# A new order of the work within a slot on TensorE, ScalarE, VectorE and GpSimd, in a pipelined window-attention kernel

**Profile.** One profiled execution on the slowest core, in us unless ns is written; L12 is line 12 of the kernel. 1 busy time (PEld: TensorE's weight loads), 2 busy tenths in 40 slices (PEclk: granted clock), 3 DMA queues, 4 the chain that ended last, 5 costly groups with the idle time before them and its releaser, 6 DMA issues.

```text
span 3611.2 us, 146776 instructions
## 1 busy us (share of the span) xinstructions
PE 3276.2 (91%) x60544; PEld 2706.7 (75%) x60544; DVE 2786.7 (77%) x4882; ACT 2404.7 (67%) x4705; POOL 2280.6 (63%) x2522
## 2 busy tenths in 40 slices
PE   3899999999999999999999999999999999999997
PEld 2777777777777777777777777777777777777775
DVE  4778778778787787787787787877877877777773
ACT  2566666666666666666667666666666676766664
POOL 3566666666666666666666666666666666666653
PEclk9999999999999999999999999999999999999995
DMA  3323333333333333333333333333333333332220
GB/s 78 85 73 84 77 79 82 81 78 81 82 77 79 87 75 80 85 77 79 86 74 80 84 78 79 85 77 79 84 81 78 82 81 77 81 85 65 70 56 23
DMA packets 385692, 280.19 MB, mean 78 GB/s; under 512 B 261927, under 2 KB 384904, under 8 KB 385032
## 3 DMA queue, kind: packets, MB, share of 16 engines
q1 hardware_dynamic: 385032, 270.81, 30.6%
HBM read 39.35 MB, written 38.54 MB: 22 GB/s over the span
## 4 chain that ended last, share of the span: by engine, by line
PE 38%; DVE 31%; issue 17%; SPq 8%; ACT 5%; DVEq 1%; POOL 0%; DMA 0%; ACTq 0%; POOLq 0%
DVE T L808 6%; PE pS L454 6%; PE pO L481 5%; PE pM L504 5%; DVE MX L815 5%; SPq L317 4%; PE pP L466 4%; PE pM L566 4%; PE pM L555 4%; DVE O L845 4%; DVE X L857 3%; PE pM L494 3%; SPq L325 3%; DVE numt L900 3%; DVE pM L887 3%
## 5 line engine op out<-in xcount | busy, mean ns | idle before, releaser
L1036 POOL TENSOR_TENSOR T<-T,MX 128x588 f32<-128x588 f32 x1024 | 1213.7, 1185 | 1231.5 <-DVE MX L815 1231.5
L808 DVE TENSOR_TENSOR T<-pS,table 128x588 f32<-128x588 f32 x1024 | 784.1, 766 | 540.6 <-PE pS L454 535.3
L481 PE MATMUL pO<-V,P 128*49 128x18 f32 x24576 | 723.4, 197 | 134.3 <-DVE O L845 134.1
L481 PEld LDWEIGHTS pO<-V,P 128*49 128x49 f32 x24576 | 693.4, 126 | 173.3 <-issue 129.3
L466 PE MATMUL pP<-K,T 113*128 113x113 f32 x6144 | 793.3, 265 | 1.1 <-ACT P L656 0.6
L815 DVE TENSOR_REDUCE MX<-T 128x12 f32<-128x588 f32 x1024 | 768.7, 751 | 2.1
L656 ACT ACTIVATE P<-pP 128x588 f32<-128x588 f32 x1024 | 675.8, 660 | 127.3 <-PE pP L466 94.3
L466 PEld LDWEIGHTS pP<-K,T 113*128 113x128 f32 x6144 | 622.3, 141 | 17.9 <-issue 1.1
L454 PE MATMUL pS<-KE,QS 128*64 128x196 bf16 (+1 forms) x8192 | 474.4, 234 | 15.9 <-DMA KE<-KS 14.9
L646 ACT ACTIVATE V<-pM 49x384 f32<-49x384 f32 x512 | 264.6, 517 | 317.2 <-PE pM L436 310.1
L454 PEld LDWEIGHTS pS<-KE,QS 128*64 128x64 bf16 x8192 | 290.4, 109 | 235.4 <-issue 164.3
(11 more groups left out here) (94 smaller groups left out, 5960.2 us busy)
## 6 DMA issues: line engine op xcount, KB each, us to landing
KE<-KS SPq DMA_DIRECT2D x512, 147.0 KB
KS<-knh SPq DMA_DIRECT2D x768, 49.0 KB, 2.0
QS<-qnh SPq DMA_DIRECT2D x768, 49.0 KB
out<-tok_out SPq DMA_DIRECT2D x384, 84.0 KB
tok_in<-x SPq DMA_DIRECT2D x224, 84.0 KB
KS<-knl SPq DMA_DIRECT2D x384, 49.0 KB, 2.0
QS<-qnl SPq DMA_DIRECT2D x384, 49.0 KB
tok_in<-x SPq DMA_DIRECT2D x224, 63.0 KB
```

The source lines that it names most:

```text
L481: mm = pe.matmul(pO[64 * w:64 * w + L, col:col + VC], P32[j % 3][:, 2 * h + w, :], V[U % 2][:, 2 * p + w, h, :, :], start=True, stop=True)
L808: dve.tensor_tensor(T[j % 4][:, :, 0:L].rearrange("p (b h) k -> p b h k", b=2), pS[:, :, 0:HALF].rearrange("p b (h k) -> p b h k", k=L), t ...
L1036: pool.tensor_tensor(t, t, MX[j % 4][:, :].unsqueeze(2).broadcast_to([128, HEADS, L]), ALU.subtract).then_inc(shifted, 1)
```

**Timings so far.**

| what | value |
|---|---|
| time, median of 3 runs | 3611.63 us (3610.34 to 3615.45) |
| the profiled execution, its own time | 3613.01 us |
| its span in the profile | 3611.2 us |
| TensorE (PE) busy | 3276.2 us, 91% of the span |
| VectorE (DVE) busy | 2786.7 us, 77% |
| ScalarE (ACT) busy | 2404.7 us, 67% |
| GpSimd (POOL) busy | 2280.6 us, 63% |
| granted TensorE clock | 0.986 of full speed |
| table added to the scores (DVE L808), mean of one | 0.766 us |
| maximum (DVE L815) | 0.751 us |
| exponentials (ACT L656) | 0.660 us |
| shift by the maximum (POOL L1036) | 1.185 us |

**Task.**

```
x = x + window_attention(group_norm(x))     # shifted 7x7 windows, 12 heads of 8
x = x + box_ratio(group_norm(x))            # box sums of width 5 along W, of width 20 along C

window_attention: qkv = xw @ qkv_w.T + qkv_b         (49 tokens a window, 64 windows an image)
                  attn = softmax(q k^T / sqrt(8) + bias + mask);  out = (attn v) @ proj_w.T + proj_b
box_ratio:        s = box5(x); num = box20(s * s); d = box20(box5(x * x)) * count
                  num / d, NaN replaced by 1
```

**Change tried.** Nothing is computed in another way. In each engine's loop the pieces of a slot stand in another order: TensorE does `times_v` ahead of `scores` and `turn_o` near the end; ScalarE does `invert` and `keep_o` ahead of `exponentials`; VectorE does `add_residual`, `invert_sums`, `divide_o`, the ratio and `result` ahead of `add_bias`; GpSimd does its pieces in another order too. Some pieces move to other slots (`HIGH_AT`, `LOW_AT`, `STAGE_AT`, `Y_AT` to `SQ_AT`, and `BOX_SQ_AT`, which is new). `scale_boxes` now comes before `scale_squares`, and two waits follow from that.

```diff
@@ -41,13 +41,13 @@
 
 
 
-LOAD_AT, FILL_AT, STATS_AT, HIGH_AT, LOW_AT = -78, -50, -49, -27, -27
+LOAD_AT, FILL_AT, STATS_AT, HIGH_AT, LOW_AT = -78, -50, -49, -29, -23
 QK_AT, V_AT, O_AT, TURN_O_AT, PROJ_AT, X1_AT, X1_STATS_AT = -15, 0, 6, 7, 8, 9, 11
-STAGE_AT = -10
+STAGE_AT = -13
 
 QK_AHEAD, X_AHEAD = (1 - QK_AT) // 4, (2 - FILL_AT) // 4
-Y_AT, PAIR_AT, FOUR_AT, BOX_AT = 45, 46, 47, 48
-SQ_AT, DEEP_AT, WIDE_AT, RATIO_AT, OUT_AT, STORE_AT = 49, 50, 51, 52, 53, 54
+Y_AT, PAIR_AT, FOUR_AT, BOX_AT, BOX_SQ_AT = 44, 44, 45, 46, 50
+SQ_AT, DEEP_AT, WIDE_AT, RATIO_AT, OUT_AT, STORE_AT = 47, 50, 51, 52, 53, 54
 
 NORM1 = dict(aggr=-21, mean=-20, dev=-20, var=-19, root=-19, scale=-18, weights=-16, high=-16, fold=-15)
 NORM2 = dict(aggr=39, mean=40, dev=40, var=41, root=41, scale=42)
@@ -579,37 +579,37 @@
             pe.wait_ge(consts_in, 16 * 5)
             pe.wait_ge(dve_fills, len(scores_operands) + 1)
             for s in range(FIRST_SLOT, END_SLOT + 1):
+                wait_for_statistics(s)
+                for j in steps(s - 3):
+                    times_v(j)
                 for j in steps(s + 1):
                     scores(j)
-                for j in steps(s - 3):
-                    times_v(j)
-                wait_for_statistics(s)
                 for U in units(s, V_AT):
                     values(U)
+                for j in steps(s - 1):
+                    turn_scores(j)
                 for U in units(s, FILL_AT):
                     turn_x(U)
-                for U in units(s, TURN_O_AT):
-                    turn_o(U)
-                for j in steps(s - 1):
-                    turn_scores(j)
-                for G in groups(s, RATIO_AT):
-                    turn_x1(G)
+                for G in groups(s, DEEP_AT):
+                    deep_squares(G)
                 for U in units(s, PROJ_AT):
                     project_o(U)
-                for U in units(s, QK_AT):
-                    qk(U)
-                for G in groups(s, DEEP_AT):
-                    deep_squares(G)
+                for m in images(s, NORM1["weights"]):
+                    norm_weights(m)
                 for G in groups(s, WIDE_AT):
                     wide_squares(G)
                     deep_y(G)
+                for G in groups(s, RATIO_AT):
+                    turn_x1(G)
+                for U in units(s, TURN_O_AT):
+                    turn_o(U)
+                for U in units(s, QK_AT):
+                    qk(U)
                 for which, at in enumerate((NORM1, NORM2)):
                     for m in images(s, at["mean"]):
                         norm_mean(m, which)
                     for m in images(s, at["var"]):
                         norm_variance(m, which)
-                for m in images(s, NORM1["weights"]):
-                    norm_weights(m)
 
 
         @block.scalar
@@ -757,6 +757,7 @@
                 act.wait_ge(den_made, G + 1)
                 if G:
                     act.wait_ge(numt_made, G)
+                    act.wait_ge(dent_made, G)
                 act.activation(rd[:, :], bankB[0:ROWS2, 0:TILES * C], ACT.Ln, bias=tiny[0:ROWS2, 0:1]
                                ).then_inc(ln_made, 1)
                 act.wait_ge(ln_made, G + 1)
@@ -765,26 +766,28 @@
             act.wait_ge(ones_ended, 1)
             act.wait_ge(dve_setup, 3)
             for s in range(FIRST_SLOT, END_SLOT + 1):
+                for G in groups(s, BOX_SQ_AT):
+                    square_box(G)
                 for U in units(s, V_AT):
                     keep_v(U)
-                for G in groups(s, SQ_AT):
-                    square(G)
+                for G in groups(s, WIDE_AT):
+                    invert(G)
+                for U in units(s, TURN_O_AT):
+                    keep_o(U)
+                for j in steps(s - 1):
+                    exponentials(j)
                 for G in groups(s, Y_AT):
                     normalise(G)
                 for U in units(s, FILL_AT):
                     keep_x(U)
-                for U in units(s, TURN_O_AT):
-                    keep_o(U)
-                for j in steps(s - 1):
-                    exponentials(j)
+                for G in groups(s, DEEP_AT):
+                    keep_squares(G)
+                for m in images(s, NORM1["high"]):
+                    high_weights(m)
+                for G in groups(s, SQ_AT):
+                    square(G)
                 for U in units(s, QK_AT):
                     high_qk(U)
-                for G in groups(s, BOX_AT):
-                    square_box(G)
-                for G in groups(s, DEEP_AT):
-                    keep_squares(G)
-                for G in groups(s, WIDE_AT):
-                    invert(G)
                 for which, at in enumerate((NORM1, NORM2)):
                     for m in images(s, at["dev"]):
                         norm_deviation(m, which)
@@ -792,8 +795,6 @@
                         norm_root(m, which)
                     for m in images(s, at["scale"]):
                         norm_scale(m, which)
-                for m in images(s, NORM1["high"]):
-                    high_weights(m)
 
 
         @block.vector
@@ -889,6 +890,7 @@
 
             def scale_boxes(G):
                 dve.wait_ge(num_made, G + 1)
+                dve.wait_ge(rd_made, G + 1)
                 if G:
                     dve.wait_ge(out_made, G)
                 dve.scalar_tensor_tensor(out=numt[:, :], in0=bankC[0:ROWS2, 0:TILES * C], scalar=TINY,
@@ -944,39 +946,40 @@
             for s in range(FIRST_SLOT, END_SLOT + 1):
                 if s == -2:
                     make_tables()
+                for U in units(s, X1_AT):
+                    add_residual(U)
                 for m in images(s, NORM1["fold"]):
                     fold(m)
+                for U in units(s, O_AT):
+                    invert_sums(U)
+                for G in groups(s, RATIO_AT):
+                    scale_boxes(G)
+                    scale_squares(G)
+                    ratio(G)
+                for G in groups(s, OUT_AT):
+                    result(G)
+                for U in units(s, O_AT):
+                    divide_o(U)
                 for j in steps(s + 1):
                     add_bias(j)
-                for G in groups(s, RATIO_AT):
-                    scale_squares(G)
-                    scale_boxes(G)
-                    ratio(G)
-                for U in units(s, X1_AT):
-                    add_residual(U)
-                for G in groups(s, OUT_AT):
-                    result(G)
-                for U in units(s, QK_AT + 1):
-                    low_k(U)
                 for U in units(s, STATS_AT):
                     stats_of_x(U)
-                for j in steps(s + 1):
-                    maximum(j)
-                for U in units(s, QK_AT):
-                    low_q(U)
-                for U in units(s, O_AT):
-                    invert_sums(U)
-                    divide_o(U)
                 for U in units(s, X1_AT):
                     if U % UNITS == UNITS - 1:
                         stats_of_x1(U)
+                for j in steps(s + 1):
+                    maximum(j)
                 for U in units(s, X1_STATS_AT):
                     if U % UNITS < UNITS - 1:
                         stats_of_x1(U)
+                for U in units(s, QK_AT + 1):
+                    low_k(U)
+                for U in units(s, QK_AT):
+                    low_q(U)
+                for m in images(s, NORM2["aggr"]):
+                    norm_mean(m, 1)
                 for m in images(s, NORM1["aggr"]):
                     norm_mean(m, 0)
-                for m in images(s, NORM2["aggr"]):
-                    norm_mean(m, 1)
 
 
         @block.gpsimd
@@ -1048,22 +1051,22 @@
             for s in range(FIRST_SLOT, END_SLOT + 1):
                 for G in groups(s, BOX_AT):
                     box(G)
+                for U in units(s, X1_AT + 1):
+                    if U % UNITS == UNITS - 1:
+                        wrap(U)
                 for j in steps(s + 1):
                     shift(j)
+                for U in units(s, X1_STATS_AT + 1):
+                    if U % UNITS < UNITS - 1:
+                        wrap(U)
+                for U in units(s, LOW_AT):
+                    low_x(U)
+                for U in units(s, HIGH_AT):
+                    high_x(U)
                 for G in groups(s, PAIR_AT):
                     pairs_of_y(G)
                 for G in groups(s, FOUR_AT):
                     fours_of_y(G)
-                for U in units(s, HIGH_AT):
-                    high_x(U)
-                for U in units(s, LOW_AT):
-                    low_x(U)
-                for U in units(s, X1_STATS_AT + 1):
-                    if U % UNITS < UNITS - 1:
-                        wrap(U)
-                for U in units(s, X1_AT + 1):
-                    if U % UNITS == UNITS - 1:
-                        wrap(U)
 
 
 # ---- launch: one core
```

**Forecast.** The prediction took TensorE, 91% busy, as the bound. Removing its three waits for VectorE, 0.95 x 256 = 244 us, gave 3367 us; with possible drain savings and small returning stalls named, it forecast 3375 us, between 3300 and 3490.

**Outcome.** Change in run time: -5.4%.

The changed kernel took 3418.49 us (median of 4 runs, 3416.45 to 3419.36) against 3610.99 us before: a ratio of 0.9464, 95% interval 0.9448 to 0.9481, so it takes 5.4% less time. The profiled execution took 3419.36 us with a span of 3417.1 us.

The account below looks back on a forecast made before the run.

Parts of the forecast that it names:

- The three waits, 244 us: TensorE's waits for VectorE's divided output, residual and ratio: all gone, 0.95 us a unit over 256 units, 244 us.
- The division was forecast to end 0.6 us before it is wanted: VectorE's division of the attention output: ends about 0.6 us before TensorE's `times_v` wants it.
- The drains, 0.1 to 0.2 us a wait: TensorE's matmul groups that no longer drain before a wait: up to another 0.1 to 0.2 us a wait may go.
- The tight chain through ScalarE: ScalarE copies `turn_o`'s output before the exponentials that the next slot's transposes need: about 2.0 us against 2.0 us of TensorE work.
- at worst in every unit (3690 us): ScalarE's exponentials behind `invert` and `keep_o` come late: TensorE waits 1.25 us, saves 0.95 us, 3690 us; slower: 0.09.
- only small stalls come back: TensorE at the chain through ScalarE and at each image's normalisation: small stalls return, no separate size given.
- 3367 us: Whole kernel: the time with all three TensorE waits for VectorE gone, 244 us.
- small stalls at the normalisation: TensorE at the normalisation of each image: small stalls come back, no separate size given.

**Why the prediction was right, and where it was off.**

**The main cause.** The kernel became faster because VectorE frees the banks before it adds the table. With that order alone, the other engines in their old order, the kernel took 3346.9 us against 3610.5 us. TensorE's waits for the divided output, the residual and the ratio, 252.3 us over the run, went to 1.6 us; other waits took the place of some of them, so its idle time fell by 138.9 us, and its busy time by 124.5 us. The order of TensorE's own work was not the cause: alone it made the kernel slower, 5004.2 us.

**The three waits, 244 us.** The prediction took all of them as removed, from the middle of the run: 0.95 us a unit. That step was right: 2.7 us of 252.3 are left in the changed kernel. The division was forecast to end 0.6 us before it is wanted; in the changed kernel it ended at 2005.26 for a start at 2005.88.

**The drains, 0.1 to 0.2 us a wait.** The prediction allowed that TensorE's busy time falls where a group of matmuls need not drain before a wait, and left this out of its point forecast. The size was right. With the staging's constant put back, so that the clock is as before (0.986), TensorE's busy time was 107.0 us lower than before (3276.2 to 3169.2), which is 0.14 us for each of three waits in 256 units. With VectorE's order alone and four output buffers, TensorE's order unchanged and the clock at 0.986, it was 147.5 us lower (3128.7), 0.19 us each. That it is the drains is argued from the overlap that the trace shows; no run separates them. The changed kernel shows only 58.3 us of it; its clock lay at 0.50 for 99 us between 200 and 3200 us, where that of the kernel before never fell.

**The tight chain through ScalarE.** The prediction feared that the copy of the attention output, moved ahead of the exponentials, would make TensorE wait, at worst in every unit (3690 us). It did not: in the trace the exponentials end at 2010.53 and the next transposes start at 2010.96, the transposes' wait for the exponentials was 0.8 us over the run, and the other new wait for that copy 10.9 us.

**The step that failed: only small stalls come back.** From 3367 us to its forecast of 3375 us the prediction left 8 us for them. The two waits below alone are 109.2 us in the changed kernel.

- SyncE's queue. The prediction looked at four engines and not at the queue that issues the stores, nor at the constant that moves the staging. In the changed kernel an input load stands between the 22 staging transfers of a pair of units and the store; the store lands late, VectorE's result waits for its buffer (134.7 us), and TensorE waits for the result (51.5 us). With the constant put back the kernel took 3342.9 us, 75.6 us less. With four output buffers it took 3313.0 us, 105.5 us less. The constant is not the only reason: with VectorE's order alone and the staging where it was, VectorE already waits 77.8 us for the store, and four buffers take that kernel from 3346.9 to 3284.3 us. The wait itself is about half of what it costs. The other half is TensorE's clock, which lay at its 1.2 GHz level for 99 us in 15 stretches; after one wait of 1.66 us it stayed there for 10 us. The Trainium skill, "TensorE: Matmul & The Clock Gate", section "HAM oscillation — how this bites in real kernels", tells of a matmul kernel in which each wait for a transfer costs clock as well as time. The trace here agrees in kind, at 5.19 us against 2.84 us for the same slot, but not for each wait: one of 1.72 us left the clock at 1.00. The Trainium skill, "Trainium Kernel Development and Optimization", section "Key Constraints", says that issuing transfers from several engines saves only the issuing engine's time. In this kernel that time is a link of the chain (1.06 us for the load that stood ahead of the store), but another queue for it was not tried.
- The wait for the statistics. It now stands at the head of TensorE's slot and holds the attention output and the scores, which need nothing of it: 57.7 us. The prediction had it as small stalls at the normalisation. Moved back behind the scores it vanished, but the time fell by 15.5 us only, to 3402.95 us, because the store's loop took up the rest (its wait grew to 86.4 us).

**How near the forecast came, and by what luck.** The forecast of 3375 us lay 43 us under the 3418.5 us measured, inside its range of 3300 to 3490 us. Two misses partly cancelled. By its sum TensorE would have kept 335 - 244 + 8 = 99 us of idle time and all of its 3276 us of busy time; it had 199.2 us idle, 100 us more, and 3217.9 us busy, 58 us less. Without the staging's move the kernel took 3342.9 us, under the forecast, and the drains are most of what the forecast left out there.

**What stays open.** The orders of ScalarE and GpSimd and the other moved slots were not tried one by one. Together with TensorE's order they cost 28.7 us once no store is waited for (3313.0 against 3284.3 us). The statistics' wait does not explain this, as TensorE's idle time is 149.6 against 153.8 us; its busy time is 31.3 us longer (3160.0 against 3128.7) at the same clock, and why is not shown.

**What to carry to other kernels.**

In a slot, let the engine that frees a scarce bank do that first, and the work that nobody waits for soon after it; look in the trace for waits that end in the second or third instruction of another engine's slot. When the compute engines are packed closer, look at the queue that issues the transfers as at one more engine: a transfer that nobody is in a hurry for must not stand ahead of one that frees a buffer. Reorder the waiting engine only together with the one it waits for, and count a wait of TensorE above its own length when the granted clock falls after it. Compare busy time as well as waits: two orders with the same idle time differed here by 31.3 us.

**What the runs showed of the hardware.**

- After a wait of 1.66 us the granted clock fell from 1.00 to 0.50 for 10 us, while after one of 0.60 us and one of 1.72 us it did not; after one of 0.93 us that came soon behind one of 0.37 us it fell. With 215 waits of 1.6 us on average in 256 units (TensorE's order alone) the mean clock was 0.746, and the same matmuls were busy for 4308.6 us in place of 3276.2.
- Removing 49.6 us of TensorE's idle time took 57.9 us of its busy time with it (four output buffers), so this kernel, bound by TensorE, gained twice what the wait showed.
- The windows ahead of a fall show 1.00, those behind it 0.50, and only the one or two in which it falls or rises show another value. The Trainium skill, "TensorE: Matmul & The Clock Gate", section "What's actually happening", names the same two, 1.2 and 2.4 GHz; by that rule a window of 0.94 or 0.72 is one in which the level changed, and the rows around them agree.
